# Node products of the first steps made while a layer waits for its first gathered rows

## The chip, the cores and the metric

One core of a Trainium2 chip. The metric is the device time of the kernel in microseconds, the median of several executions.

## The reference, cut to what matters

A graph network of two EdgeConv layers over N = 100,000 nodes with C = 128 channels and E = 125,000 sorted edges (100,000 of them loops of a node to itself), then a residual and a layer norm:

```python
def _edgeconv(x, src, dst, wa, ba, g, be, rm, rv, wb, bb):
    x_i = x[dst]
    x_j = x[src]
    m = jnp.concatenate([x_i, x_j - x_i], axis=-1)
    m = jax.nn.relu(m @ wa.T + ba)
    m = (m - rm) * (g * jax.lax.rsqrt(rv + BN_EPS)) + be
    m = m @ wb.T + bb
    return jax.ops.segment_sum(m, dst, num_segments=x.shape[0])
...
h = _edgeconv(x, src, dst, w1a, ...)
h = jax.nn.relu(h)
h = h / jnp.maximum(jnp.linalg.norm(h, axis=-1, keepdims=True), NORM_EPS)
return _edgeconv(h, src, dst, w2a, ...)
...
x = _layernorm(x + that, axis=-1)
```

## The kernel before

Each layer goes over the nodes in 131 steps of 768. A loop edge needs only its node's row, so it is a node product: the rows are loaded in order, turned on TensorE (ps_x), split into two fp32r parts by ScalarE and VectorE (x_part), multiplied (ps_u), passed through relu (act_t) and multiplied again into ps_z. The other edges of a step, up to 254, need rows from anywhere: GpSimd gathers them in four indirect transfers a step, TensorE turns them (ps_g), and two products with a relu between give messages (ps_e), which one-hot matrices add into the same ps_z. Gathers of step i wait until the rows of step i - 2 have been turned, as there are two buffers; node rows are loaded into two buffers as well. Layer 1 gathers from what layer 0 stored, so its first full gather waits for the last store of layer 0. In a step, TensorE runs the first products of step i + 1, the turn of the edges of i + 2, the sums of step i, and the turn of the nodes of i + 3.

Of the kernel before, what the change touches and what calls it, by code (L numbers as in the profile page):

```python
# [57 lines left out]
def exists(i, back):  # L58

    return not isinstance(i, int) or i >= back  # L60


def gnn_kernel(nc, x, src, dst, weights, out):
# [4 lines left out]
    NSUB = STEPS * HALVES  # L68
    SETS = -(-NSUB * PARTS // 128)
    LAST = STEPS - 1  # L70
    assert E % ROW == 0 and C == 128 and STEPS % 2 == 1
    assert SUBH + CAP + 1 <= WIN - ROW and (E - WIN) % UNIT == 0 and ROW % UNIT == 0
    SET_STEPS = 128 // (HALVES * PARTS)
# [22 lines left out]
    with ExitStack() as ctx:  # L96
# [188 lines left out]
        def all_stored(eng, L):  # L285

            eng.wait_ge(L["stored"][0], loads(LAST) + 16)
            eng.wait_ge(L["stored"][1], loads(LAST - 1))

# [7 lines left out]
        def over_steps(eng, step, first=0, until=LAST, unrolled=2):  # L297
# [6 lines left out]
            with eng.Fori(first, until - 1, unrolled) as i:  # L304
                for j in range(unrolled):
                    step(i + j, j % 2)

        def to_come(i):

            return not isinstance(i, int) or i <= LAST  # L310

# [15 lines left out]
        def _(sp):  # L327
# [35 lines left out]
            for L in layers:  # L363
                if L.n == 1:

                    all_stored(sp, layers[0])

                lag = 1 + L.n

                def load_residual(i, slot, s):  # L370
                    if exists(i, 2):
                        sp.wait_ge(L["z_read"][s], i - 1)
                    sp.dma_start(res_in[:, slot, s, :], rows_of(x, i)[:, s, :]).then_inc(L["res_loaded"][2 * slot + s], 16)

                def store(i, slot):
                    sp.wait_ge(L["out_made"], i + 1)
                    sp.dma_start(rows_of(OUT[L.n], i),
                                 y_out[:, slot, :, :].rearrange("p (s t) c -> p s (t c)", s=HALVES)
                                 ).then_inc(L["stored"][slot], 16)

                def store_last():
                    sp.wait_ge(L["stored"][1], loads(LAST - 1))
                    for s, made in enumerate(("out_begun", "out_made")):
                        sp.wait_ge(L[made], 1 if L.n == 0 and s == 0 else STEPS)
                        sp.dma_start(rows_of(OUT[L.n], LAST)[:, s, :],
                                     y_out[:, 0, s * TILES:(s + 1) * TILES, :].rearrange("p t c -> p (t c)")
                                     ).then_inc(L["stored"][0], 16)

                def step(i, slot):
                    if L.n == 1 and exists(i, 1):  # L390
                        for s in range(HALVES):
                            load_residual(i + 1, 1 - slot, s)
                    if exists(i, lag):
                        store(i - lag, (slot + lag) % 2)
                    if to_come(i + 5):
                        load(L, i + 5, 1 - slot)

                if L.n == 1:
                    for i in range(2):
                        for s in range(HALVES):  # L400
                            load_residual(i, i, s)
                for i in range(2, 5):
                    load(L, i, i % 2)
                first = 4
                for i in range(4):
                    step(i, i % 2)
                if L.n == 0:
                    first = 28
                    for i in range(4, first):
                        step(i, i % 2)  # L410
                        if i >= 14 and i % 2 == 0 and i < 26:
                            load_all((i - 14) // 2)
                with sp.Fori(first, LAST - 6, 2) as i:
                    step(i, 0)
                    step(i + 1, 1)
                for i in range(LAST - 6, LAST):
                    step(i, i % 2)
                if L.n == 0:
                    sp.wait_ge(L["xt_ps"], STEPS * HALVES)
                    sp.wait_ge(L["stored"][0], loads(0))  # L420
                    load(layers[1], 0, 0)
                    sp.wait_ge(L["stored"][1], loads(1))
                    load(layers[1], 1, 1)
                for i in range(LAST - lag, LAST):
                    store(i, i % 2)
                store_last()
# [114 lines left out]
        def _(pe):  # L541
# [43 lines left out]
            for L in layers:  # L585
# [80 lines left out]

                def step(i, slot):
                    edge_first_products(i + 1, 1 - slot)
                    node_first_products(i + 1, 1 - slot)
                    if exists(i, 1) and to_come(i + 2):  # L670
                        turn_edges(i + 2, slot)
                    message_products(i + 1, 1 - slot)
                    if n == 0 and isinstance(i, int):
                        set_work(i)
                    if exists(i, 1):
                        node_sums(i, slot, 0)
                        node_sums(i, slot, 1)
                    edge_sums(i, slot, 0)
                    edge_sums(i, slot, 1)
                    if not exists(i, 1):  # L680
                        turn_edges(2, 0)
                    if n == 0 and isinstance(i, int):
                        set_done(i)
                    if to_come(i + 3):
                        turn_nodes(i + 3, 1 - slot)

                def set_work(i):
# [32 lines left out]
                    pe.wait_ge(v_split, 1)  # L720
                node_sums(0, 0, 0)
                node_sums(0, 0, 1)
                turn_edges(0, 0)
                edge_first_products(0, 0)
                if n == 0:
                    pe.wait_ge(v_moved, 48)
                message_products(0, 0)
                turn_edges(1, 1)
                turn_nodes(2, 0)
                if n == 0:  # L730
                    over_steps(pe, step, 0, 4)
                    step(4, 0)
# [39 lines left out]
        def _(act):  # L772
# [8 lines left out]
            for L in layers:  # L781
# [3 lines left out]
                def copy_edges(i, slot):  # L785

                    act.wait_ge(L["gt_ps"], i + 1)
                    nc.scalar.activation(g_t[:, slot, :], ps_g[:], ACT.Copy).then_inc(L["gt_made"], 1)  # L788
# [62 lines left out]
                            done.then_inc(L["out_made"], 1)  # L851

                def step(i, slot):
                    if exists(i, 1) and to_come(i + 2):
                        round_nodes(i + 2, slot)
                    relu_messages(i + 1, 1 - slot)
                    if n == 0 and exists(i, 1):
                        root_of(i - 1, 1 - slot)
                    elif n == 1 and exists(i, 2):
                        normalise(i - 2, slot, (0,))  # L860
                    relu_nodes(i + 1, 1 - slot)
                    round_messages(i + 1, 1 - slot)
                    if n == 1 and exists(i, 1):
                        root_of(i - 1, 1 - slot)
                    if to_come(i + 2):
                        copy_edges(i + 2, slot)
                    round_rests(i + 1, 1 - slot)
                    if n == 0:
                        relu_out(i, slot, 0)
                        relu_out(i, slot, 1)  # L870
                    elif exists(i, 2):
                        normalise(i - 2, slot, (1, 2, 3, 4, 5))

                round_nodes(0, 0)
                relu_nodes(0, 0)
                round_nodes(1, 1)
                copy_edges(0, 0)
                relu_messages(0, 0)
                round_messages(0, 0)
                copy_edges(1, 1)  # L880
                round_rests(0, 0)
                round_nodes(2, 0)
                all_steps(act, step, unrolled=2 + 2 * n)
                if n == 0:
                    root_of(LAST - 1, 1)
# [24 lines left out]
        def _(dve):  # L910
# [220 lines left out]
            for L in layers:  # L1131
# [115 lines left out]
                def step(i, slot, at=0):  # L1247

                    if exists(i, 1):
                        for s in range(HALVES):  # L1250
                            if n == 0:
                                square_sums(i - 1, 1 - slot, s)
                            else:
                                residual(i - 1, 1 - slot, s)
                        if n == 0:
                            floor(i - 1, 1 - slot)
                        if to_come(i + 2):
                            turn(i + 2, slot)
                        if n == 0:
                            inverse_root(i - 1, 1 - slot)  # L1260
                            normalise(i - 1, 1 - slot)
                        else:
                            variances(i - 1, 1 - slot)
                    if n == 0:
                        between(i)
                    messages(i + 1, 1 - slot, at)
                    if n == 1 and exists(i, 1):
                        inverse_root(i - 1, 1 - slot)
                        shift_of(i - 1, 1 - slot)
# [5 lines left out]
                turn(1, 1)  # L1275
                if n == 1:
                    place(0, 3)
                messages(0, 0)
                turn(2, 0)
                if n == 0:  # L1280
                    for i in range(LAST):
                        step(i, i % 2)
# [128 lines left out]
```

## Time and profile before

| | |
|---|---|
| time, median of 3 runs | 1633.94 us (1630.97 to 1635.16) |
| profiled execution | 1636.39 us, span 1634.6 us |
| TensorE matmul busy | 1576.4 us (96%) |
| VectorE busy | 1429.8 us (87%) |
| ScalarE busy | 1325.4 us (81%) |
| GpSimd busy | 1028.2 us (63%) |
| chain that ended last | PE 86%, DMA 4%, issue 3%, DVE 3%, POOL 2% |

Layer 0's first gathers are issued from 35 us, layer 1's first full gather from 838 us. The granted clock is the share of full speed (2.4 GHz) at which TensorE ran; 0.50 is the lower level, 1.2 GHz. Line numbers are those of the kernel before.

### The profile page before, as it was taken

The page shows a single profiled execution, that of the slowest core. Times are in us where ns is not written, and L with a number is a line of the kernel's source. Part 1 is how long each engine was busy: PE and PEld are TensorE (multiplying, and loading weights), DVE is VectorE, ACT ScalarE, POOL GpSimd, SP SyncE. Part 2 cuts the span into 40 slices and gives each one's busy share as a digit, 9 for nine tenths or more (in the row PEclk, how much of TensorE's full clock was granted, in tenths as well). Part 3 has the DMA queues.
Part 4 walks back from the last instruction along what each step waited for, and adds up shares of the span by engine and source line. Part 5 has one row for each costly group of instructions (what it writes and reads, how often), then busy time and mean ns, then how long its engine had stood idle before and what let it go on. Part 6 is the DMA issues. An engine that isn't in the chain of part 4 may idle for free.

```text
span 1634.6 us, 47116 instructions
## 1 busy us (share of the span) xinstructions
PE 1576.4 (96%) x14502; PEld 1524.7 (93%) x14502; DVE 1429.8 (87%) x5960; ACT 1325.4 (81%) x3147; POOL 1028.2 (63%) x1074
## 2 busy tenths in 40 slices
PE   2899999999999999999979999999999999999997
PEld 2899999999999999999969999999999999999997
DVE  7798889988898988988848888999899899989898
ACT  1577777777777777777748999999999999999998
POOL 2776667666676667666636666666666666666662
PEclk7999999999999999999989999999999999999999
DMA  2566655655555555555547777778777777777875
GB/s 54 158 205 184 187 179 173 182 178 175 173 181 178 178 170 174 177 179 179 163 138 222 242 241 245 241 244 246 245 244 243 237 245 246 243 241 244 246 240 182
DMA packets 218050, 330.97 MB, mean 202 GB/s; under 512 B 32171, under 2 KB 200365, under 8 KB 217988
## 3 DMA queue, kind: packets, MB, share of 16 engines
q1 hardware_dynamic: 183811, 259.51, 48.1%
q0 software_dynamic: 34176, 70.80, 17.4%
q8 instruction: 18, 0.29, 0.1%
q14 instruction: 45, 0.36, 0.1%
HBM read 227.17 MB, written 103.02 MB: 202 GB/s over the span
## 4 chain that ended last, share of the span: by engine, by line
PE 86%; DMA 4%; issue 3%; DVE 3%; POOL 2%; ACT 1%; DVEq 0%; POOLq 0%; ACTq 0%
PE ps_z L651 19%; PE ps_u L625 15%; PE ps_z L661 14%; PE ps_x L602 10%; PE ps_g L592 7%; PE ps_e L636 7%; PE ps_e L612 6%; PE ps_e L613 6%; POOL gathered L497 2%; DMA gathered<-in_x_dram,edge_idx 2%; PE ps_e L633 2%; DMA gathered<-h_dram,edge_idx 1%; ACT y_out L846 1%; DVE packed L992 0%; DVE found L987 0%
## 5 line engine op out<-in xcount | busy, mean ns | idle before, releaser
L497 POOL DMA_INDIRECT gathered<-in_x_dram,edge_idx x524 | 518.3, 989 | 273.6 <-issue 139.5
L497 POOL DMA_INDIRECT gathered<-h_dram,edge_idx x524 | 495.2, 945 | 298.0 <-PE ps_g L592 149.9
L651 PE MATMUL ps_z<-wp,act_t 128*128 128x128 f32 x3144 | 395.6, 276 | 1.8 <-DVE y_sum L1196 0.9
L651 PEld LDWEIGHTS ps_z<-wp,act_t 128*128 128x128 f32 x3144 | 372.9, 192 | 2.5 <-issue 1.4
L625 PE MATMUL ps_u<-x_part,wl_part 128*128 128x384 f32 x1572 | 369.9, 370 | 2.2 <-ACT x_part L794 1.4
L846 ACT ACTIVATE y_out<-y_sum,shift,rinv 128x128 f32<-128x128 f32 x783 | 327.7, 484 | 0.9 <-DVE shift L1244 0.9
L661 PE MATMUL ps_z<-msg_part,onehot 128*128 128x128 bf16 x4716 | 306.4, 219 | 0.0
L625 PEld LDWEIGHTS ps_u<-x_part,wl_part 128*128 128x128 f32 x1572 | 285.1, 189 | 16.7 <-ACT x_part L794 1.7
L818 ACT ACTIVATE act_t<-ps_u,cols 128x768 f32<-128x768 f32 x262 | 235.2, 898 | 75.0 <-PE ps_u L625 73.4
L661 PEld LDWEIGHTS ps_z<-msg_part,onehot 128*128 128x128 bf16 x4716 | 286.1, 98 | 3.1
L1148 DVE TENSOR_TENSOR x_part<-ps_x,x_part 128x384 fp32r<-128x384 f32 x524 | 264.6, 546 | 2.3 <-ACT x_part L794 2.3
L794 ACT ACTIVATE x_part<-ps_x 128x384 fp32r<-128x384 f32 x524 | 225.1, 483 | 0.4 <-PE ps_x L602 0.4
L1179 DVE CUSTOM_DVE_ANT_0 squares<-z_relu 128x128 f32<-128x128 f32 x786 | 177.9, 288 | 50.2 <-ACT z_relu L826 49.9
L602 PE MATMUL ps_x<-ident,x_in 128*128 128x128 f32 x1572 | 219.5, 276 | 0.2 <-DMA x_in<-h_dram 0.2
L1200 DVE BATCH_NORM_STATS2 stats<-y_sum 128x6 f32<-128x128 f32 x786 | 178.1, 282 | 9.0
L592 PE MATMUL ps_g<-ident,gathered 128*128 128x128 f32 x1048 | 159.0, 274 | 13.6 <-DMA gathered<-in_x_dram,edge_idx 8.5
L602 PEld LDWEIGHTS ps_x<-ident,x_in 128*128 128x128 f32 x1572 | 171.4, 143 | 0.6 <-DMA x_in<-h_dram 0.4
L788 ACT ACTIVATE g_t<-ps_g 128x512 f32<-128x512 f32 x262 | 153.3, 585 | 16.2 <-PE ps_g L592 16.1
L636 PE MATMUL ps_e<-wp,msg_t 128*128 128x128 f32 x1048 | 160.7, 276 | 0.0
L826 ACT ACTIVATE z_relu<-ps_z 128x384 f32<-128x384 f32 x262 | 122.4, 489 | 47.2 <-PE ps_z L661 46.4
L612 PE MATMUL ps_e<-g_t,wr_t 128*128 128x256 f32 x524 | 158.2, 384 | 1.4 <-ACT g_t L788 1.4
L613 PE MATMUL ps_e<-g_t,wd_t 128*128 128x256 f32 x524 | 156.8, 381 | 0.0
(131 smaller groups left out, 1974.4 us busy)
## 6 DMA issues: line engine op xcount, KB each, us to landing
x_in<-in_x_dram SPq DMA_DIRECT2D x131, 384.0 KB
x_in<-h_dram SPq DMA_DIRECT2D x131, 384.0 KB
res_in<-in_x_dram SPq DMA_DIRECT2D x262, 192.0 KB
h_dram<-y_out SPq DMA_DIRECT2D x130, 384.0 KB
out_dram<-y_out SPq DMA_DIRECT2D x130, 384.0 KB
gathered<-in_x_dram,edge_idx POOLq DMA_INDIRECT x524
gathered<-h_dram,edge_idx POOLq DMA_INDIRECT x524
all_next_i<-in_dst_dram SPq DMA_DIRECT2D x2, 242.2 KB
```

The lines of the kernel that those rows point to most:

```text
L497: nc.gpsimd.indirect_dma_start(out=gathered[:, slot, k, :], out_offset=None, in_=table, in_offset=bass.IndirectOffsetOnAxis(ap=edge_idx[:, ...
L592: last = nc.tensor.transpose(ps_g[:, k * SLOTS:(k + 1) * SLOTS], gathered[:, slot, k, :], ident[:])
L602: last = nc.tensor.transpose(ps_x[:, s, t * PN:(t + 1) * PN], x_in[:, slot, s, t * C:(t + 1) * C], ident[0:PN, 0:PN])
L612: nc.tensor.matmul(pre, wr_t[:, n, :], g_t[:, slot, 0:2 * SLOTS], start=True, stop=False)
L613: nc.tensor.matmul(pre, wd_t[:, n, :], g_t[:, slot, 2 * SLOTS:], start=False, stop=True).then_inc(L["pre_ps"], 1)
L625: last = nc.tensor.matmul(ps_u[:, s, 0:SUB], wl_part[:, n, w, :], x_part[:, slot, k, s * SUB:(s + 1) * SUB], start=(w + k == 0), stop=(k = ...
L636: last = nc.tensor.matmul(ps_e[:, (2 + s) * C:(3 + s) * C], msg_t[:, slot, s * SLOTS:(s + 1) * SLOTS], wp[:, n, :], start=False, stop=(s = ...
L651: nc.tensor.matmul(ps_z[0:PN, s, t * C:(t + 1) * C], act_t[:, slot, at:at + PN], wp[:, n, :], start=(t == 0), stop=False)
L661: last = nc.tensor.matmul(ps_z[0:PN, s, t * C:(t + 1) * C], onehot[:, slot, s, t * PN:(t + 1) * PN], msg_part[:, slot, k, s * C:(s + 1) * ...
L818: nc.scalar.activation(act_t[:, slot, :].rearrange("p (s c) -> p s c", s=HALVES), ps_u[:, :, 0:SUB], ACT.Relu, bias=bias).then_inc(L["act_ ...
L846: done = nc.scalar.activation(y_out[:, slot, t, :], y_sum[:, slot, t, :], ACT.Identity, bias=shift[:, slot, t:t + 1], scale=rinv[:, slot, ...
L1148: V.tensor_tensor(x_part[:, slot, 1, s * SUB:(s + 1) * SUB], ps_x[:, s, 0:SUB], x_part[:, slot, 0, s * SUB:(s + 1) * SUB].bitcast(F32), AL ...
```

## The change

Before the first edges of a layer are turned, TensorE now also makes the node products of steps 1 and 2 and turns the node rows of steps 2 and 3; ScalarE and VectorE make the matching parts there. The steps 0 and 1 leave that work out. In layer 1 the rows of steps 2 and 3 are loaded before the wait for layer 0's last store and ahead of the residual loads, which before came first.

```diff
@@ -68,6 +68,7 @@
     NSUB = STEPS * HALVES
     SETS = -(-NSUB * PARTS // 128)
     LAST = STEPS - 1
+    AHEAD = 3
     assert E % ROW == 0 and C == 128 and STEPS % 2 == 1
     assert SUBH + CAP + 1 <= WIN - ROW and (E - WIN) % UNIT == 0 and ROW % UNIT == 0
     SET_STEPS = 128 // (HALVES * PARTS)
@@ -305,6 +306,10 @@
                 for j in range(unrolled):
                     step(i + j, j % 2)
 
+        def made_before(i):
+
+            return isinstance(i, int) and i < AHEAD
+
         def to_come(i):
 
             return not isinstance(i, int) or i <= LAST
@@ -363,6 +368,9 @@
             for L in layers:
                 if L.n == 1:
 
+                    for i in range(2, 4):
+                        sp.wait_ge(layers[0]["stored"][i % 2], loads(i))
+                        load(L, i, i % 2)
                     all_stored(sp, layers[0])
 
                 lag = 1 + L.n
@@ -399,7 +407,7 @@
                     for i in range(2):
                         for s in range(HALVES):
                             load_residual(i, i, s)
-                for i in range(2, 5):
+                for i in range(2 + 2 * L.n, 5):
                     load(L, i, i % 2)
                 first = 4
                 for i in range(4):
@@ -666,7 +674,8 @@
 
                 def step(i, slot):
                     edge_first_products(i + 1, 1 - slot)
-                    node_first_products(i + 1, 1 - slot)
+                    if not made_before(i + 1):
+                        node_first_products(i + 1, 1 - slot)
                     if exists(i, 1) and to_come(i + 2):
                         turn_edges(i + 2, slot)
                     message_products(i + 1, 1 - slot)
@@ -681,7 +690,7 @@
                         turn_edges(2, 0)
                     if n == 0 and isinstance(i, int):
                         set_done(i)
-                    if to_come(i + 3):
+                    if to_come(i + 3) and exists(i, 1):
                         turn_nodes(i + 3, 1 - slot)
 
                 def set_work(i):
@@ -720,13 +729,16 @@
                     pe.wait_ge(v_split, 1)
                 node_sums(0, 0, 0)
                 node_sums(0, 0, 1)
+                node_first_products(1, 1)
+                turn_nodes(2, 0)
+                node_first_products(2, 0)
+                turn_nodes(3, 1)
                 turn_edges(0, 0)
                 edge_first_products(0, 0)
                 if n == 0:
                     pe.wait_ge(v_moved, 48)
                 message_products(0, 0)
                 turn_edges(1, 1)
-                turn_nodes(2, 0)
                 if n == 0:
                     over_steps(pe, step, 0, 4)
                     step(4, 0)
@@ -851,14 +863,15 @@
                             done.then_inc(L["out_made"], 1)
 
                 def step(i, slot):
-                    if exists(i, 1) and to_come(i + 2):
+                    if exists(i, 2) and to_come(i + 2):
                         round_nodes(i + 2, slot)
                     relu_messages(i + 1, 1 - slot)
                     if n == 0 and exists(i, 1):
                         root_of(i - 1, 1 - slot)
                     elif n == 1 and exists(i, 2):
                         normalise(i - 2, slot, (0,))
-                    relu_nodes(i + 1, 1 - slot)
+                    if not made_before(i + 1):
+                        relu_nodes(i + 1, 1 - slot)
                     round_messages(i + 1, 1 - slot)
                     if n == 1 and exists(i, 1):
                         root_of(i - 1, 1 - slot)
@@ -874,12 +887,15 @@
                 round_nodes(0, 0)
                 relu_nodes(0, 0)
                 round_nodes(1, 1)
+                relu_nodes(1, 1)
+                round_nodes(2, 0)
+                relu_nodes(2, 0)
+                round_nodes(3, 1)
                 copy_edges(0, 0)
                 relu_messages(0, 0)
                 round_messages(0, 0)
                 copy_edges(1, 1)
                 round_rests(0, 0)
-                round_nodes(2, 0)
                 all_steps(act, step, unrolled=2 + 2 * n)
                 if n == 0:
                     root_of(LAST - 1, 1)
@@ -1254,7 +1270,7 @@
                                 residual(i - 1, 1 - slot, s)
                         if n == 0:
                             floor(i - 1, 1 - slot)
-                        if to_come(i + 2):
+                        if exists(i, 2) and to_come(i + 2):
                             turn(i + 2, slot)
                         if n == 0:
                             inverse_root(i - 1, 1 - slot)
@@ -1275,8 +1291,9 @@
                 turn(1, 1)
                 if n == 1:
                     place(0, 3)
+                turn(2, 0)
+                turn(3, 1)
                 messages(0, 0)
-                turn(2, 0)
                 if n == 0:
                     for i in range(LAST):
                         step(i, i % 2)
```

## Rows read from the trace of the kernel before

**Rows 1.** Timeline of layer 0's start: start us, us, engine, line, operation.

```profile
39.66 16.60 SPq L341 DMA_DIRECT2D x_in<-in_x_dram  x4
...
40.66 0.94 POOL L497 DMA_INDIRECT gathered<-in_x_dram,edge_idx  x1 [0.30 <-issue]
...
43.81 0.83 PE L592 MATMUL ps_g<-ident,gathered 128*128 128x128 f32 x4 [3.67 <-DMA gathered<-in_x_dram,edge_idx]
```

**Rows 2.** Timeline of layer 1's start, the first turn of gathered rows.

```profile
845.16 1.12 PE L592 MATMUL ps_g<-ident,gathered 128*128 128x128 f32 x4 [4.84 <-DMA gathered<-h_dram,edge_idx]
```

**Rows 3.** Stretches: bounds, length, busy (instructions), PEclk, DMA share, GB/s.

```profile
42.00:44.00 2.00, 0.19 (x2) 0.19 (x3) 0.00 (x0) 0.00 (x0) 1.70 (x2) 1.00 1.05 387
840.00:842.00 2.00, 0.32 (x3) 0.13 (x2) 0.00 (x0) 0.00 (x0) 1.39 (x3) 1.00 0.79 234
880.00:950.00 70.00, 69.88 (x651) 67.58 (x650) 62.16 (x260) 65.92 (x167) 44.84 (x48) 1.00 0.77 243
```

**Rows 4.** Chain of waits in step 1 of layer 0: start us, us, what.

```profile
55.20 0.66 PE ps_x L602 x6
...
57.02 1.05 PE ps_u L625 x6
```

## The prediction

> Once a layer runs, TensorE is the bound: from 880 to 950 us it is busy for 69.88 of 70.00 us [rows 3]. The change acts only at the two layer starts, where TensorE stands 3.67 us and 4.84 us for the first gathered rows [rows 1, 2].
>
> Moved into each gap are two node products (1.05 us each, as the chain of waits has it) and two turns of node rows (0.66 us), 3.4 us at full clock [rows 4]. So at most 2 x 3.4 = 6.8 us leaves the busy part, and more if the filled gap also avoids the slow edge work behind it: the first four edge turns took 0.83 and 1.12 us [rows 1, 2].
>
> Little of that should reach the end. In layer 0 the node loads of steps 2 and 3 go out at 39.66 us and arrive with the burst of 42 to 44 us [rows 1, 3]; only then come the turn, ScalarE's and VectorE's halves, the product and the second turn. I estimate that the first edge turn starts at about 46.4 instead of 43.81 us. GpSimd may not gather for step 2 before that turn is over, and a step of four gathers takes 5.0 us (each 0.94 us after 0.30 us of issue) [rows 1], so step 3's rows come about 1.3 us later than they were used before: minus the clock's gain and the shorter steps, layer 0 loses about 1 us. In layer 1 the rows of steps 2 and 3 are loaded earlier and the clock is back at 1.00 from 840 us [rows 3], so I estimate that the filler is over at about 844.5, ahead of the gathered rows at 845.16. The edge chain there could run 3 to 4 us earlier, but the gathers' 5 us a step let only about 1.8 us of it through. Sum: 1.0 - 1.8 = -0.8 us, about 1633.
>
> The strongest way to the other side: the early node load of layer 1 and the late first edge turn of layer 0 both hold up the gathers, 3 us each, the moved work only filled waits of the edge chain before, and the kernel takes about 1639 us.
>
> I predict 1633.0 us, 8 times in 10 between 1628.5 and 1636.5 us. Faster by over 0.3%: 0.14; within 0.3%: 0.80; slower by over 0.3%: 0.06.

## The result and the profile after

The kernel takes 1636.72 us (median of 20 runs, 1634.53 to 1641.63), against 1633.32 us for the kernel before (20 runs): ratio 1.0022, 95% interval 1.0015 to 1.0029, thus 3.6 us slower by the ratio (2.4 to 4.7).

The two profiled spans, 1634.5 us after and 1634.6 us before, do not show it. The execution of before that was profiled took 1636.39 us, 3 us more than its median. From its turn of step 4's node rows (61.25 us) to the last message part of layer 0 (828.25 us) it needs 767.0 us, and the seven other traces of this study, which do the same work there, need 762.9 to 765.0. Part of that is three waits for gathers between 174 and 212 us, 2.3 us in all, which the trace after does not have. From the turn of step 4's nodes in layer 1 to the end the eight traces spread as well, from 770.2 to 772.4 us. So the layer starts are compared below mark by mark, and not the spans.

Layer 0's start after, timeline of TensorE and of the load queue; these lines answer to [rows 1]:

```profile
39.84 8.39 SPq L346 DMA_DIRECT2D x_in<-in_x_dram  x4
...
43.44 1.13 PE L610 MATMUL ps_x<-ident,x_in 128*128 128x128 f32 x6 [2.07 <-DMA x_in<-in_x_dram]
...
47.67 0.60 PE L600 MATMUL ps_g<-ident,gathered 128*128 128x128 f32 x4
...
49.08 0.94 POOL L505 DMA_INDIRECT gathered<-in_x_dram,edge_idx  x1 [3.54 <-PE ps_g L600]
...
60.99 1.12 PE L600 MATMUL ps_g<-ident,gathered 128*128 128x128 f32 x4 [2.17 <-DMA gathered<-in_x_dram,edge_idx]
...
65.99 0.82 PE L610 MATMUL ps_x<-ident,x_in 128*128 128x128 f32 x6
```

The node loads go out at 39.84 us, much as before (39.66). TensorE stands 2.07 us for them, makes the product of step 2 and turns step 3's nodes, at a granted clock of 0.66 (43 to 48 us), and turns the first gathered rows at 47.67 us instead of 43.81. GpSimd, with both buffers taken, starts on step 2 only at 49.08 us, after 3.54 us of waiting for that turn. Then TensorE waits 2.17 us for step 3's rows.

The chain of waits after, in the same place (start us, us, what); its last rows are the steady step and answer to [rows 4]:

```profile
58.25 2.69 DMA gathered<-in_x_dram,edge_idx
...
60.99 1.12 PE ps_g L600 x4
...
63.17 1.98 PE ps_z L659 x12
...
66.16 0.66 PE ps_x L610 x6
...
67.68 1.06 PE ps_u L633 x6
68.74 0.44 PE ps_g L600 x4
...
69.73 1.34 PE ps_z L659 x12
```

The node turn and the node product cost 0.66 and 1.06 us, as before. Behind the wait the same work is slower: four turns 1.12 us against 0.44, twelve node sums 1.98 us against 1.34.

Stretches after (bounds, length, busy us and instructions of PE, PEld, DVE, ACT, POOL, then the granted clock, DMA share, GB/s); the first, second and last answer to [rows 3]:

```profile
42.00:44.00 2.00, 0.56 (x5) 0.57 (x6) 0.00 (x0) 0.30 (x1) 1.60 (x2) 0.98 1.04 379
840.00:842.00 2.00, 2.00 (x17) 1.97 (x16) 0.90 (x3) 0.14 (x1) 1.70 (x2) 1.00 0.80 243
55.00:61.00 6.00, 3.00 (x29) 2.13 (x28) 3.57 (x19) 2.73 (x7) 4.47 (x6) 1.00 0.17 44
61.00:65.00 4.00, 4.00 (x22) 3.93 (x23) 2.81 (x6) 1.29 (x3) 3.09 (x4) 0.58 0.45 148
880.00:950.00 70.00, 70.00 (x653) 68.09 (x652) 62.69 (x261) 66.87 (x167) 45.32 (x48) 1.00 0.77 242
```

From 55 to 61 us TensorE is busy for 3.00 of 6.00 us, and from 61 to 65 the clock is granted at 0.58, largely the lower level of 1.2 GHz. The same stretch before, where the node work still stood in the steps:

```profile
55.00:61.00 6.00, 5.97 (x53) 5.57 (x52) 5.07 (x21) 4.54 (x11) 4.74 (x5) 1.00 0.47 121
61.00:66.00 5.00, 5.00 (x44) 4.85 (x42) 4.91 (x22) 4.06 (x10) 3.79 (x4) 1.00 0.67 212
```

The section "HAM oscillation — how this bites in real kernels" of the Trainium skill's page "TensorE: Matmul & The Clock Gate" has it that a wait for a DMA between groups of matmuls can bring the clock down, so that the next group starts slow and pays half of its slow time. Here the trace agrees in kind: behind the 2.17 us wait for the gather the clock is granted at 0.58. By an estimate from this row, four microseconds at 0.58 lose 4 x 0.42 = 1.7 us against full speed; the marks below give 1.66 us.

Layer 1's start after; the turn of gathered rows at 846.03 us answers to [rows 2]:

```profile
833.80 0.88 PE L610 MATMUL ps_x<-ident,x_in 128*128 128x128 f32 x6 [0.27 <-DMA x_in<-h_dram]
...
840.80 1.30 PE L633 MATMUL ps_u<-x_part,wl_part 128*128 128x384 f32 x6
...
844.88 0.82 PE L610 MATMUL ps_x<-ident,x_in 128*128 128x128 f32 x6
846.03 0.66 PE L600 MATMUL ps_g<-ident,gathered 128*128 128x128 f32 x4 [0.34 <-DMA gathered<-h_dram,edge_idx]
...
859.31 0.78 PE L600 MATMUL ps_g<-ident,gathered 128*128 128x128 f32 x4 [2.70 <-DMA gathered<-h_dram,edge_idx]
...
860.95 2.54 PE L659 MATMUL ps_z<-wp,act_t 128*128 128x128 f32 x12
...
864.33 0.83 PE L610 MATMUL ps_x<-ident,x_in 128*128 128x128 f32 x6
```

Here the filler fits: TensorE works until 845.7 us and waits 0.34 us for the first gathered rows instead of 4.84. But at step 3 it waits 2.70 us for a gather, and the node sums after it take 2.54 us, again at a low clock (0.66 from 859 to 864 us).

The marks of layer 0 in all traces, one execution of each kernel (us from the start; "first" is the first turn of gathered rows, "third" that of step 3's, "nodes 4" the turn of step 4's node rows, where each kernel has done the same work):

| kernel | first | third | from first | nodes 4 | from third |
|---|---|---|---|---|---|
| before | 43.81 | 57.91 | 14.10 | 61.25 | 3.34 |
| change in layer 1 alone (layer 0 as before) | 43.69 | 58.19 | 14.50 | 61.52 | 3.33 |
| before, more buffers | 43.90 | 58.31 | 14.41 | 61.65 | 3.34 |
| after | 47.67 | 60.99 | 13.32 | 65.99 | 5.00 |
| change in layer 0 alone | 48.39 | 61.62 | 13.23 | 66.65 | 5.03 |
| after, edges first | 43.59 | 58.77 | 15.18 | 62.16 | 3.39 |
| after, early loads | 44.97 | 58.54 | 13.57 | 63.57 | 5.03 |
| after, more buffers | 48.03 | 58.93 | 10.90 | 62.57 | 3.64 |

After against before: 3.86 us from the later first turn, -0.78 up to the third, 1.66 behind it, together 4.74 us.

### The profile page after: what moved, and what is told of

Same layout as the page of the kernel before. It is cut to its first block, busy times and chain, and to the rows that moved or that the text cites. A ratio compares the mean times of both kernels' runs of the same rounds, so it can differ in the third digit from the quotient of the medians.

```text
span 1634.5 us, 47118 instructions
## 1 busy us (share of the span) xinstructions
PE 1574.4 (96%) x14502; PEld 1522.7 (93%) x14502; DVE 1429.8 (87%) x5960; ACT 1328.5 (81%) x3147; POOL 1028.8 (63%) x1074
## 4 chain that ended last, share of the span: by engine, by line
PE 92%; DVE 2%; DMA 2%; issue 1%; POOL 1%; ACT 1%; SPq 0%; DVEq 0%; POOLq 0%; ACTq 0%
PE ps_z L659 21%; PE ps_u L633 16%; PE ps_z L669 15%; PE ps_x L610 10%; PE ps_e L644 7%; PE ps_g L600 7%; PE ps_e L620 7%; PE ps_e L621 7%; PE ps_e L641 2%; POOL gathered L505 1%; DMA gathered<-in_x_dram,edge_idx 1%; DMA gathered<-h_dram,edge_idx 1%; DVE packed L1008 0%; DVE found L1003 0%; ACT y_out L858 0%
```

## The experiments

**The change in layer 1 alone.** Loads, products and turns of layer 0 are those of before.

```diff
+    MADE = (1,)
...
-                node_first_products(1, 1)
-                turn_nodes(2, 0)
-                node_first_products(2, 0)
-                turn_nodes(3, 1)
+                if n in MADE:
+                    node_first_products(1, 1)
+                    turn_nodes(2, 0)
+                    node_first_products(2, 0)
+                    turn_nodes(3, 1)
...
```

> Only layer 1 is changed, layer 0 runs as before. Theory A (the loss is layer 0's: the first edge turn comes after node work that waits for loads, and this holds up the gathers; layer 1 gains a little): the kernel is 1 to 2 us faster than before, about 1631.8 us, and the first turn of gathered rows in layer 1 starts about 12.2 us after that layer's first node turn (before 13.2). Theory B (the early node loads of layer 1 compete with the last stores and the gathers): 2 us or more slower than before, about 1636 us. Theory C (steps without the moved work run no faster in either layer, each pays about 1.7 us): about 1635 us.

Measured: 1634.21 us against 1633.54, ratio 1.0003 (0.9993 to 1.0014). The difference lies between 1.1 us faster and 2.3 us slower. The gain of 1 to 2 us of theory A is missing but for its very edge, and the first gathered rows are turned 13.18 us after the layer's first node turn, not 12.2. The 1.7 us of theory C lie within the interval, B's 2 us and more only at its edge. So layer 1's share is small, and its sign is open. Behind the first steps the clock was at its lower level:

```profile
849.00:855.00 6.00, 3.31 (x31) 2.61 (x31) 3.59 (x12) 1.76 (x4) 4.48 (x6) 0.94 0.26 63
855.00:861.00 6.00, 5.41 (x30) 5.29 (x31) 2.40 (x13) 1.39 (x4) 4.68 (x5) 0.50 0.38 111
```

**The change in layer 0 alone.** The same with `MADE = (0,)`, and layer 1's loads in the order of before.

> Only layer 0 is changed, layer 1 runs as before. Theory A: 3.5 to 5 us slower than before, about 1637.5 us, thus slower than the whole change; the turn of step 3's gathered rows starts near 61 us (before 57.9) after a wait for the gather of about 2 us. Theory B: no difference to before, about 1633.3 us. Theory C: about 1635 us.

Measured: 1639.13 us against 1633.54, ratio 1.0031 (1.0019 to 1.0043), 5.1 us slower by the ratio (3.1 to 7.0). Theories B and C fall; the loss is layer 0's. Its turn of step 3's gathered rows on TensorE, and the sums behind it:

```profile
61.62 0.66 PE L598 MATMUL ps_g<-ident,gathered 128*128 128x128 f32 x4 [2.49 <-DMA gathered<-in_x_dram,edge_idx]
...
62.98 2.77 PE L657 MATMUL ps_z<-wp,act_t 128*128 128x128 f32 x12
...
66.65 0.82 PE L608 MATMUL ps_x<-ident,x_in 128*128 128x128 f32 x6
```

**The whole change, edges first in layer 0.** All the moved work stays in front of the steps. The first turn of gathered rows, and ScalarE's copy of it, go between the product of step 1 and the turn of step 2's nodes, that is ahead of the part of the moved work that waits for loads.

```diff
                 node_first_products(1, 1)
+                if n == 0:
+                    turn_edges(0, 0)
                 turn_nodes(2, 0)
                 node_first_products(2, 0)
                 turn_nodes(3, 1)
-                turn_edges(0, 0)
+                if n == 1:
+                    turn_edges(0, 0)
...
                 relu_nodes(1, 1)
+                if n == 0:
+                    copy_edges(0, 0)
                 round_nodes(2, 0)
```

> The whole change, but in layer 0 the first gathered rows are turned and copied before the turn of step 2's node rows; the same work is moved. Theory A: the gathers of step 2 start at about 45.5 us instead of 49.1, step 3's edge turn comes near 58 us instead of 61, and the kernel takes about 1632 to 1633 us, 3.5 us or more below the whole change. Theory C (the order of the edge turn is not the cause): within 1 us of the whole change, about 1636.7 us.

Measured: 1634.97 us against 1633.54, ratio 1.0013 (1.0004 to 1.0021). GpSimd, in the timeline, does not stop before step 2 (45.77 us), and the third turn comes at 58.77 us with the clock at 1.00 behind it:

```profile
44.52 0.94 POOL L505 DMA_INDIRECT gathered<-in_x_dram,edge_idx  x1 [0.30 <-issue]
45.77 0.94 POOL L505 DMA_INDIRECT gathered<-in_x_dram,edge_idx  x1 [0.30 <-issue]
```

```profile
55.00:59.00 4.00, 2.06 (x15) 1.37 (x13) 2.63 (x17) 2.34 (x6) 3.09 (x4) 1.00 0.22 55
59.00:63.00 4.00, 4.00 (x46) 3.98 (x45) 3.92 (x10) 2.16 (x6) 3.09 (x4) 1.00 0.45 141
```

The marks went as theory A says, 3.83 us earlier at the fourth node turn than after the whole change. The median came down by 1.75 us, half of what was expected, and the interval still overlaps that of the whole change. The kernel is still slower than before, by 2.1 us (0.7 to 3.4). The traced execution, 1633.09 us, is the fastest of its 12, so its marks may flatter this kernel.

**The whole change, node loads of layer 0 issued early.**

```diff
             load(layers[0], 1, 1)
+            load(layers[0], 2, 0)
+            load(layers[0], 3, 1)
             sp.wait_ge(v_split, 1)
...
-                for i in range(2 + 2 * L.n, 5):
+                for i in range(4, 5):
```

> The whole change, but layer 0's node loads of steps 2 and 3 are issued ahead of the copies of the bias rows, so step 2's rows are there when the filler begins. Theory A: the turn of step 2's node rows starts at about 41.2 us instead of 43.4, the first edge turn at about 44.4 instead of 47.7, and the kernel takes about 1632.5 to 1634 us. If the wait for the node load is only a small part and the chain of product, relu and second turn is what delays the edges, the first edge turn comes near 46.5 and the kernel takes about 1635.5 us. Theory C: no difference to the whole change, about 1636.7 us.

Measured: 1634.80 us against 1633.54, ratio 1.0006 (0.9997 to 1.0015). Step 2's nodes are turned at 41.39 us and the first gathered rows at 44.97, 2.7 us earlier than after the whole change, near theory A's 44.4; the time is 0.8 us above its range. TensorE's timeline still shows the wait at step 3 and the slow sums:

```profile
41.39 0.82 PE L612 MATMUL ps_x<-ident,x_in 128*128 128x128 f32 x6
...
44.97 0.60 PE L602 MATMUL ps_g<-ident,gathered 128*128 128x128 f32 x4
...
58.54 0.66 PE L602 MATMUL ps_g<-ident,gathered 128*128 128x128 f32 x4 [2.19 <-DMA gathered<-in_x_dram,edge_idx]
...
59.84 2.77 PE L661 MATMUL ps_z<-wp,act_t 128*128 128x128 f32 x12
...
63.57 0.82 PE L612 MATMUL ps_x<-ident,x_in 128*128 128x128 f32 x6
```

**The whole change with two more gather buffers in layer 0.** Steps 2 and 3 gather into buffers and count on semaphores of their own; the first turn stays late.

```diff
+        gathered_more = sb("gathered_more", [128, 2, 4, C])
...
-                    if i >= 2:
+                    more = L.n == 0 and i in (2, 3)
+                    if i >= 2 and not more:
                         pool.wait_ge(L["gt_ps"], i - 1)
...
-                            out=gathered[:, slot, k, :], out_offset=None, in_=table,
+                            out=(gathered_more if more else gathered)[:, slot, k, :], out_offset=None, in_=table,
```

> The whole change, with two more buffers for the gathered rows of steps 2 and 3 of layer 0, so that these gathers no longer wait for the first edge turns. The first edge turn stays late, at about 47.7 us. Theory A (the late turn costs through the held gathers and the wait and half clock behind it): no wait for a gather at step 3, whose edge turn starts at about 58.8 us instead of 61.0, no half clock behind it, the turn of step 4's node rows at about 62.2 us instead of 66.0, and the kernel takes about 1634 us. Theory D (the edge chain itself, 3.9 us late, is the loss, and the gathers would have come in time anyway): step 3's edge turn stays near 61 us and the kernel within 1 us of the whole change, about 1636.7 us.

Measured: 1635.11 us against 1633.52, ratio 1.0010 (1.0001 to 1.0019). TensorE's timeline:

```profile
48.03 0.60 PE L609 MATMUL ps_g<-ident,gathered 128*128 128x128 f32 x4
...
56.67 0.61 PE L609 MATMUL ps_g<-ident,gathered_more 128*128 128x128 f32 x4
...
58.93 0.60 PE L609 MATMUL ps_g<-ident,gathered_more 128*128 128x128 f32 x4
...
62.57 0.83 PE L620 MATMUL ps_x<-ident,x_in 128*128 128x128 f32 x6
```

With the first turn as late as after (48.03 us), the third comes at 58.93 us without any wait, 10.90 us behind it and not 13.32. This is theory A's mark; D's 61 us is out. The time lies between the two theories, 1.1 us above A's 1634 and 1.6 us below D's 1636.7, and the traced execution, 1633.49 us, is the fastest of its 11. So the late turn costs through the gathers that it holds; that this is all of its cost is not shown.

The section "Why a DMA increments its semaphore by 16 and not by 1" of the Trainium skill's page "DMA: Bandwidth & Descriptors" asks for one semaphore per buffer in flight, and the edit keeps to that; no run here shows what a shared one would do.

**The control: the kernel before with the same buffers.**

> The control: the kernel before with the same two more buffers. Theory A: the gathers were hardly in its way (step 3's edge turn came 14.1 us after the first one, two gather steps and a landing need about 13.2 us), so it gains 0 to 1 us at most: about 1633 us, step 3's edge turn near 57.5 us. If the gathers' hold limited the kernel before as well, it gains 2 us or more.

Measured: 1633.74 us against 1633.52, ratio 0.9999 (0.9990 to 1.0008), with the third turn at 58.31 us. The gathers' hold was not in the way of the kernel before, so the buffers repair a harm of the change only.

## Why the prediction was wrong

**The main cause.** The kernel became 3.6 us slower mainly because layer 0's first gathered rows are turned on TensorE 3.9 us later (47.67 instead of 43.81 us), behind node work that itself waits for loads issued at 39.8 us. With two gather buffers, GpSimd may not gather for step 2 before that turn; it stood 3.54 us for it. TensorE then waited 2.17 us for step 3's rows and ran the work behind the wait at a granted clock of 0.58. At step 4's node turn the kernel is 4.7 us behind. With the change in layer 0 alone it took 1639.13 us against 1633.54; with the change in layer 1 alone 1634.21. Each of three repairs of layer 0 took back 1.6 to 1.9 us of a loss of 3.4 us between medians: turning the gathered rows ahead of the turn of step 2's nodes gave 1634.97 us, loading the nodes earlier 1634.80, more buffers 1635.11, where the whole change takes 1636.72 and the kernel before 1633.3 to 1633.5. The intervals of the three against the kernel before still touch or overlap that of the whole change; what sets them apart are the waits and marks in the traces. The same buffers in the kernel before changed nothing (ratio 0.9999, 0.9990 to 1.0008).

**That little of the moved work (two products and two turns in each layer, 6.8 us) would come off the end: right.** Before, the products and turns stood where TensorE would have waited for ScalarE's copies and for gathers. From 55 to 61 us it was busy for 5.97 of 6.00 us with them and for 3.00 without. In all layer starts where the gathers had the old buffers, the turn of step 3's gathered rows (the third turn below) came 13.2 to 15.2 us behind the turn of the first gathered rows, whatever the steps held (in layer 0, 14.10 before and 13.32 after).

**That layer 0 would lose about 1 us: the right sign, a fifth of the size.** The path was as forecast: late node loads, late first edge turn, held gathers. The first turn was put at 46.4 us and came at 47.67, since the filler between the node rows' arrival and that turn took 4.2 us at a granted clock of 0.66 (with the node loads issued early it took 3.6 us at 1.00). The third was put 1.3 us later than before and came 3.1 us later: 1.3 us of the difference are the first turn's, and 0.5 us the gathers', since eight of them took from 49.08 to 58.25 us for their starts alone and the last needed 2.69 us to land. The failed step is the subtraction behind it, "minus the clock's gain and the shorter steps": nothing was to be subtracted behind the third turn. TensorE had waited 2.17 us for the gathers there, the clock behind that wait was granted at 0.58, and this added 1.66 us. The loss forecast as 1.0 us is 4.7 us in the trace.

**That layer 1 would gain 1.8 us: wrong.** With the change in layer 1 alone the kernel was between 1.1 us faster and 2.3 us slower than before. From the layer's first node turn to the turn of step 4's nodes, three traces with layer 1 as before took 31.13, 30.69 and 31.86 us, and five with it changed took 30.53, 32.76, 30.69, 30.82 and 29.93: means of 31.2 and 30.9. The early node load did not hold up the first gathered rows, which were turned 12.2 to 13.2 us after the layer's first node turn instead of 13.2 to 13.7. The filler fitted in front of them in two of the five, where TensorE still waited 0.34 and 0.24 us for them; in the other three it went on to them without a wait. The third turn came 13.3 to 13.6 us behind the first instead of 14.1 to 14.9. But in four of the five TensorE's clock was low behind it (granted at 0.50 to 0.66), and from the third turn to the nodes of step 4 they took 5.0 to 6.0 us instead of 3.3 to 3.4. The fifth kept the clock at 1.00, took 3.4 us there, and is the shortest of all.

**The way to the other side that the prediction named** (held gathers in both layers, moved work that only filled waits, 1639 us) names most of the mechanism. Its 3 us in layer 1 did not come; layer 0 alone paid. The range ended at 1636.5 us, 0.2 us short. With the two terms as the traces have them, 4.7 us for layer 0 and -0.3 us for layer 1, the sum is 4.4 us, which lies within the measured 2.4 to 4.7. As both terms come from few traced executions, that it comes so near is in part luck.

**What stays open.** The repairs do not show the whole loss to be the late turn's. With layer 0's first gathered rows turned ahead of the turn of step 2's nodes, and with more gather buffers, the kernel is still 2.1 and 1.6 us slower than before by the ratios. Their traces show 0.7 and 1.1 us at step 4 of layer 0, against a mean of 61.47 us in the three traces with layer 0 as before, but these two traces are of the fastest executions of their kernels, 1.9 and 1.6 us under the medians. It may be that TensorE's clock stays up in layer 0 there and not in most executions; no trace of a slower one shows it. With the node loads issued early it is the other way round: the trace is 2.1 us late at step 4, the time 1.0 us by the ratio. The rest is within what single executions differ by, and was not located.

## What to carry to other kernels

Before idle time is filled, ask what the filler itself waits for and what the work behind it releases: a turn that frees a gather buffer belongs ahead of the filler, even if nothing needs its result yet. Work taken out of the first steps gains little where a paced producer, here GpSimd with 1.25 us a gather, sets when the steps can run. It had filled waits there, and without it TensorE waited up to 2.7 us for gathers, and its clock dropped in seven of the ten changed layer starts that were traced. And where two profiled spans agree but the medians do not, compare marks within the traces, since one execution can be 3 us off its median.

## What the runs showed of the hardware that was not expected

The clock fell after thin stretches and not after others that look the same. Two kernels run the same code in layer 1. In the one whose layer 0 turns the first gathered rows ahead of the turn of step 2's nodes, TensorE was busy for 2.62 of 6.00 us and the clock then came down to 0.57; in the one with more gather buffers in layer 0 it was busy for 2.77 of 6.00 us and the clock stayed at 1.00. The stretches of the two (bounds, length, busy us of PE, PEld, DVE, ACT, POOL, granted clock, DMA share, GB/s):

```profile
850.00:856.00 6.00, 2.62 (x21) 1.92 (x19) 4.34 (x18) 1.37 (x3) 4.48 (x6) 1.00 0.44 119
856.00:860.00 4.00, 4.00 (x29) 3.94 (x29) 1.96 (x7) 1.39 (x4) 3.09 (x4) 0.57 0.22 57
```

```profile
852.00:858.00 6.00, 2.77 (x27) 2.08 (x25) 4.22 (x18) 1.65 (x4) 4.78 (x5) 1.00 0.34 87
858.00:862.00 4.00, 4.00 (x46) 3.95 (x45) 2.31 (x8) 1.80 (x6) 2.84 (x4) 1.00 0.34 105
```

So the busy share of such a stretch alone does not tell whether the clock will fall. The same layer start took 5.03 us from its third turn of gathered rows to the nodes of step 4 in one trace and 3.39 us in the other, a difference of 1.6 us. What decides it is not shown.
